# Mask pieces loaded to half the partitions, full-row mask matmuls in layer 1, two operations of each scan step on POOL

## The diff under test

A layer-0 mask piece is loaded to partitions 0 to 63 only and POOL copies it to the others. The small bf16 tables are loaded ahead of the rest, and the "spread" table on its own. In layer 1 ScalarE seeds four tiles of a chunk from a transposed byte mask, and the other three take one full-row matmul each with a matrix of 0.5. POOL makes layer 1's mask from bytes and the ternary weights; the sums of absolute weights come ahead of the units. The units are in another order, and five more are left for the time of the first maxima. The combining matmuls go among the last pair's chunks. POOL computes the decay product and adds the outer product in each scan step. The carries' first matmuls go ahead of their chain, each in a bank of its own.

```diff
+        MASKS_FIRST, MASKS_LATER = 3, [1, 3, 5, 7]
...
-                if k < ACH and (L == 0 or u % 3 < 2):
+                if k < ACH and (L == 0 or u != 2):
...
-            for i in range(4):
+            load_ctx(0)
+            sp.dma_start(cb[:, 0:512], cb_d[:, 0:512]).then_inc(ld_bf, 16)
+            for i in range(1, 4):
                 load_ctx(i)
-            sp.dma_start(cb[:, :], cb_d).then_inc(ld_bf, 16)
+            sp.dma_start(cb[:, CB["spread"]], cb_d[:, CB["spread"]]).then_inc(ld_spread, 16)
...
                 a, b = BW * piece, BW * (piece + 1)
-                for half in range(2):
-                    sp.dma_start(mask[64 * half:64 * half + 64, a:b], mask0_d[:, a:b]).then_inc(ld_mask[piece], 16)
+                sp.dma_start(mask[0:64, a:b], mask0_d[:, a:b]).then_inc(ld_mask[piece], 16)
...
-                    if L == 1 and i == 3:
-                        sp.wait_ge(x_ready, 1)
-                        for half in range(2):
-                            sp.dma_start(mask_lo[64 * half:64 * half + 64, 0:T // 2].bitcast(i32),
-                                         mask1_d).then_inc(ld_mask1, 16)
...
+                        sp.dma_start(seed1[:, :, :].rearrange("p t n -> p (t n)"), mask1T_d).then_inc(ld_seed1, 16)
                         sp.dma_start(rows[:, :], rows_d.broadcast_to([N, N_ROWS])).then_inc(ld_rest, 16)
                         sp.dma_start(w[:, W_EARLY:W_ALL], w_d[:, W_EARLY:W_ALL]).then_inc(ld_rest, 16)
+                if L == 0:
+                    sp.wait_ge(a_maxed, ACH * PAIRS)
+                    for half in range(2):
+                        sp.dma_start(mask[64 * half:64 * half + 64, T - T // 4:T].bitcast(i32), mask1_d).then_inc(ld_mask1, 16)
...
+            def double_mask(j):
+                for c in range(*MASK_GROUPS[j]):
+                    pool.wait_ge(ld_mask[c], 16)
+                    pool.tensor_copy(mask[UPPER, BW * c:BW * (c + 1)], mask[0:64, BW * c:BW * (c + 1)]).then_inc(m_doubled, 1)
+                    pool.wait_ge(m_doubled, c + 1)
+            double_mask(0)
+            double_mask(1)
             mask_rest(0)
             for j in range(len(MASK_GROUPS)):
+                if j + 2 < len(MASK_GROUPS):
+                    double_mask(j + 2)
...
             add_bias(0, "bo0")
+            pool.wait_ge(ld_mask1, 32)
+            for c in range(BCH):
+                pool.wait_ge(b_scored, BCH * (PAIRS - 1) + c + 1)
+                pool.tensor_scalar(mask_hm[:, BW * c:BW * (c + 1)], mask[:, T - T // 4:T].bitcast(u8)[:, BW * c:BW * (c + 1)],
+                                   -BIG, None, ALU.mult).then_inc(m1_ready, 1)
             ln_power(1)
             add_bias(1, "b_out")
             ln_power(2)
...
-            pair_values(1, range(PAIRS))
+            pair_values(1, range(2))
+            pool.wait_ge(once("w_inv"), 1)
+            for i, name in enumerate(("gate", "up", "down")):
+                link("pool", pool, pool.tensor_scalar(wtmp[:, 0, :], W(name), winv[:, i:i + 1], 0.5, ALU.mult, ALU.is_gt))
+                link("pool", pool, pool.tensor_scalar(wtmp[:, 1, :], W(name), winv[:, i:i + 1], -0.5, ALU.mult, ALU.is_lt))
+                pool.tensor_tensor(wq[:, i, :], wtmp[:, 0, :], wtmp[:, 1, :], ALU.subtract).then_inc(once("ternary"), 1)
+                pool.wait_ge(once("ternary"), i + 1)
+            pair_values(1, range(2, PAIRS))
             add_bias(3, "bo1")
             ln_power(4)
             pool.wait_ge(once("kk_sq"), 1)
             pool.tensor_tensor(head_inv, head_sum, mhalf[0:N, 0:H], ALU.pow).then_inc(once("kk_pow"), 1)
             pool.wait_ge(once("kk_pow"), 1)
+            decayed = once("decayed")
+            pool.wait_ge(once("vk_ready"), 1)
+            before = first
+            for s in range(STEPS):
+                if s:
+                    pool.wait_ge(once("stepped"), s)
+                pool.tensor_tensor(prod2, before, at(along[:, 1, :], s), ALU.mult).then_inc(decayed, 1)
+                pool.wait_ge(decayed, 2 * s + 1)
+                pool.tensor_tensor(prod2[:, :, 0, :], prod2[:, :, 0, :], at(vk, s, False), ALU.add).then_inc(decayed, 1)
+                pool.wait_ge(decayed, 2 * s + 2)
+                before = states[:, s, :, :, :]
...
-                more(L, ACH if L == 0 else 2)
...
-                more(L, UNITS - BEFORE_A - upto[0] if L == 0 else 0)
+                more(L, UNITS - BEFORE_A - upto[0] if L == 0 else 1)
...
                     tile_keys(L, p, c, i, start=(i == BANK), stop=False)
+                    u = wide[n % 2][:, 128 * i:128 * i + 128]
+                    t = slice(BW * c + 128 * i, BW * c + 128 * i + 128)
                     if L == 0:
-                        u = wide[n % 2][:, 128 * i:128 * i + 128]
                         j = 128 * (i - BANK)
-                        mm(u, mask_hm[:, BW * c + 128 * i:BW * c + 128 * i + 128], constb("rep"), start=False, stop=False)
+                        mm(u, mask_hm[:, t], constb("rep"), start=False, stop=False)
                         mm(u, mask_lo[:, CW * c + j:CW * c + j + 128], constb("rep"), start=False, stop=(i == BT - 1))
+                    else:
+                        mm(u, mask_hm[:, t], constb("half"), start=False, stop=(i == BT - 1))
             def pass_b_head(L, p, c):
-                g = PAIRS * L + p
-                n = BCH * g + c
-                if L == 0:
-                    pe.wait_ge(seeded, n + 1)
-                    for i in range(BANK):
-                        last = tile_keys(L, p, c, i, start=False, stop=True, seeded_bank=True)
-                else:
-                    for i in range(BANK):
-                        tile_keys(L, p, c, i, start=(i == 0), stop=False)
-                    for j in range(BANK):
-                        for i, half in ((j, 0), (j + BANK, 64)):
-                            if i < BT:
-                                t = slice(128 * (BT * c + i), 128 * (BT * c + i) + 128)
-                                last = mm(wide[n % 2][:, 128 * i:128 * i + 128], mask_hm[half:half + 64, t],
-                                          constb("rep")[half:half + 64, :], start=False,
-                                          stop=(i in (BANK - 1, BT - 1)))
+                n = BCH * (PAIRS * L + p) + c
+                pe.wait_ge(seeded, n + 1)
+                for i in range(BANK):
+                    last = tile_keys(L, p, c, i, start=False, stop=True, seeded_bank=True)
                 last.then_inc(b_scored, 1)
...
-                pe.wait_ge(evac["act"], UNITS)
+            def prime(L):
+                e, n = evac_count(L, UNITS - 1)
+                pe.wait_ge(evac[e], n)
...
-                if L == 0:
-                    prime()
+                prime(L)
...
+                        if p + 1 == PAIRS and c >= 3:
+                            combine(L, range(4 * (c - 3), min(4 * (c - 2), H - 2)))
...
-                            combine(L, range(0, H - 2))
...
-            more(1, 5)
+            more(1, 3)
...
-            more(1, 1)
...
-            more(1, 3)
+            more(1, 2)
...
-            more(1, 3)
+            more(1, 2)
...
-            for c in range(SEGS - 1):
-                u = bank[c % 2][:, 0:128]
-                if c >= 2:
-                    pe.wait_ge(once("carry"), c - 1)
-                last = mm(u, bdU[:, c, :], ident, start=True, stop=(c == 0))
-                if c:
-                    pe.wait_ge(once("carry"), c)
-                    last = mm(u, bdP[:, c - 1, :], carryT[:, c - 1, :], start=False, stop=True)
-                last.then_inc(once("carried"), 1)
+            mm(carry_bank(0), bdU[:, 0, :], ident, start=True, stop=True).then_inc(once("carried"), 1)
+            pe.wait_ge(once("along"), len(ORDER))
+            for c in range(1, 6):
+                mm(carry_bank(c), bdU[:, c, :], ident, start=True, stop=False)
+            for c in range(1, SEGS - 1):
+                pe.wait_ge(once("carry"), c)
+                mm(carry_bank(c), bdP[:, c - 1, :], carryT[:, c - 1, :], start=False,
+                   stop=True).then_inc(once("carried"), 1)
+                if c == 1:
+                    mm(carry_bank(6), bdU[:, 6, :], ident, start=True, stop=False)
...
+                act.wait_ge(m_doubled, MASK_GROUPS[j][1])
...
+            def seed(L, n):
...
-                    if n >= 2:
+                    if n >= BCH * PAIRS * L + 2:
                         act.wait_ge(exped, n - 1)
+                    held = (seed0, seed1)[L][:, BANK * c:BANK * c + BANK, :]
                     A(wide[n % 2][:, 0:128 * BANK].rearrange("p (t h q) -> p t h q", t=BANK, h=2),
-                      seed0[:, BANK * c:BANK * c + BANK, :].unsqueeze(2).broadcast_to([128, BANK, 2, N]),
-                      ACT.Copy).then_inc(seeded, 1)
+                      held.unsqueeze(2).broadcast_to([128, BANK, 2, N]), ACT.Copy,
+                      scale=1.0 if L == 0 else -BIG).then_inc(seeded, 1)
...
-                if L == 0:
```

(99 more changed lines are left out.)

9 lines of the change are left out of this document (removed).

## The program it belongs to

```python
def cross(x, ctx, mask):            # 16 heads of 8; x: 64x128, ctx: 6272x128
    q, k, v = heads(x @ Wq.T + bq), heads(ctx @ Wk.T + bk), heads(ctx @ Wv.T + bv)
    s = q @ k.T / sqrt(8) + mask    # layer 0: float mask added; layer 1: masked keys get -inf
    return merge(softmax(s) @ v) @ Wo.T + bo
x = x + cross(layernorm(x), ctx, mask0)
x = x + self_attention(layernorm(x))
x = x + routed_ffn(layernorm(x))
x = x + cross(layernorm(x), ctx, mask1)
# the scan, per head, S is 8x8, 64 steps:
#   S = S * exp(w_t) + (S @ a_t) b_t^T + v_t k_t^T ;  o_t = S @ r_t
x = x + rwkv(layernorm(x))
x = x + ternary_ffn(layernorm(x))
```

## Baseline

| what | before |
|---|---|
| time, 3 runs | 413.28, 413.78, 409.70 us |
| the profiled execution | 413.03 us, span 411.3 us, mean granted PE clock 0.868 |
| PE, busy | 323.0 us (79%) |
| VectorE (DVE), busy | 251.5 us (61%) |
| ScalarE (ACT), busy | 195.5 us (48%) |
| POOL, busy | 43.8 us (11%) |
| chain that ended last, by engine | PE 60%, DVE 17%, DMA 9%, issue 5%, ACT 4% |
| DMA moved | 41.94 MB |

### Profiler output for the unedited kernel

The page is one execution under the profiler, slowest core; times in us unless marked ns, Lnnn a source line. Parts: engine busy times, 40 slices in busy tenths (PEclk is TensorE's granted clock), DMA queues, the critical chain, the costliest instruction groups (busy, mean ns, idle before and its releaser), DMA issues.

```text
span 411.3 us, 9706 instructions
## 1 busy us (share of the span) xinstructions
PE 323.0 (79%) x3911; PEld 224.0 (54%) x3911; DVE 251.5 (61%) x822; ACT 195.5 (48%) x272; POOL 43.8 (11%) x48
## 2 busy tenths in 40 slices
PE   3578978999999999887776988999999994705521
PEld 1235836777777778545462555666666763304400
DVE  5178287787887744342339576787777304796266
ACT  2147617788788886268850224445545640200000
POOL 5006350000000100000001000000001000200200
PEclk9999978999999999579997579999999995675555
DMA  7999799555253002524359215234530000000000
GB/s 254 335 310 306 242 259 261 117 106 108 67 120 69 3 2 71 145 67 138 115 146 198 54 26 119 59 89 94 119 71 2 2 3 0 1 0 2 0 0 3
DMA packets 19244, 41.94 MB, mean 102 GB/s; under 512 B 2688, under 2 KB 13696, under 8 KB 19072
## 3 DMA queue, kind: packets, MB, share of 16 engines
q1 hardware_dynamic: 19200, 41.33, 38.5%
HBM read 31.65 MB, written 9.67 MB: 100 GB/s over the span
## 4 chain that ended last, share of the span: by engine, by line
PE 60%; DVE 17%; DMA 9%; issue 5%; ACT 4%; SPq 3%; POOL 1%; DVEq 0%; POOLq 0%; ACTq 0%
PE outb L726 13%; PE bank L644 11%; PE wide L661 9%; DMA keys<-key_parts 4%; PE wide L702 4%; PE wide L563 3%; PE wide L566 3%; DVE junk L1139 3%; DMA cb<-in_tables_bf 3%; PE wide L684 2%; PE wide L685 2%; PE wide L581 2%; SPq L404 2%; DMA key_parts<-keys 1%; PE wide L885 1%
## 5 line engine op out<-in xcount | busy, mean ns | idle before, releaser
L1004 ACT ACTIVATE probs<-wide 128x896 f32<-128x896 f32 x112 | 102.0, 913 | 87.7 <-PE wide L702 67.4
L661 PE MATMUL wide<-qstack,keys 99*128 99x128 bf16 x784 | 95.2, 225 | 0.0
L644 PE MATMUL bank<-keys,qstack 96*128 96x448 bf16 x224 | 84.9, 380 | 12.1 <-DVE cmax L1139 9.0
L1139 DVE CUSTOM_DVE_ANT_0 junk<-bank,mask 128x448 bf16<-128x448 f32 x112 | 66.5, 623 | 19.3 <-PE bank L644 17.6
L1139 DVE CUSTOM_DVE_ANT_0 junk<-bank,mask_hm 128x448 bf16<-128x448 f32 x112 | 65.6, 622 | 17.5 <-PE bank L644 16.6
L661 PEld LDWEIGHTS wide<-qstack,keys 99*128 99x128 bf16 x784 | 65.5, 100 | 18.2 <-issue 4.5
L726 PE MATMUL outb<-probs,vpair 128*18 128x128 f32 x1568 | 62.1, 282 | 0.9 <-ACT probs L1004 0.8
L726 PEld LDWEIGHTS outb<-probs,vpair 128*18 128x18 f32 x1568 | 44.5, 100 | 8.8 <-issue 1.9
L644 PEld LDWEIGHTS bank<-keys,qstack 96*128 96x128 bf16 x224 | 22.1, 99 | 34.8 <-DVE cmax L1139 19.9
L990 ACT ACTIVATE wide<-seed 128x512 f32<-128x512 f32 x56 | 33.6, 601 | 6.9 <-PE wide L711 5.2
L505 POOL COPY vpair<-values 128x784 f32<-128x784 f32 x16 | 13.5, 841 | 183.3 <-PE outb L726 169.1
(11 more groups left out here) (268 smaller groups left out, 376.3 us busy)
## 6 DMA issues: line engine op xcount, KB each, us to landing
key_parts<-kparts SPq DMA_DIRECT2D x14, 336.0 KB, 2.9
keys<-key_parts SPq DMA_DIRECT2D x14, 336.0 KB, 4.6
keys<-key_parts SPq DMA_DIRECT2D x16, 252.0 KB, 3.9
mask<-in_mask SPq DMA_DIRECT2D x14, 224.0 KB, 12.4
keys<-key_parts SPq DMA_DIRECT2D x14, 224.0 KB, 5.0
ctxT<-in_ctxT SPq DMA_DIRECT2D x3, 896.0 KB, 8.1
key_parts<-keys SPq DMA_DIRECT2D x8, 336.0 KB, 4.3
keys<-key_parts SPq DMA_DIRECT2D x16, 168.0 KB, 3.9
```

The costliest lines, as they stand in the source:

```text
L644: mm(bank[a % 2][:, 0:AW], qstack[0:QK, p, :], keys[kb][0:QK, a * AW:(a + 1) * AW], start=True, stop=True).then_inc(a_scored, 1)
L661: return mm(wide[n % 2][:, 128 * i:128 * i + 128], keys[g % KEY_BUFS][0:QKM, t], qstack[0:QKM, p, :], start=start, stop=stop, skip_group_c ...
L1004: A(probs[n % PROB_BUFS][:, :], wide[n % 2][:, 0:BW], ACT.Exp).then_inc(exped, 1)
L1139: V.tensor_tensor_reduce(out=junk[:, a % 2, :], in0=bank[a % 2][:, 0:AW], in1=m[:, a * AW:(a + 1) * AW], scale=1.0, scalar=-3e38, op0=ALU. ...
```

## A guess before measuring

The prediction took DMA as the bound before the first attention, ScalarE as busy between the attentions and PE as full in layer 1's scored stretch. Gains of 6 + 5 + 10 + 1.5 + 2 = 24.5 us gave 389 us, range 379 to 402.

## Timing with the edit

Faster: a run takes 5.6% less time than it did.

The changed kernel took 388.81 us (median of 4 runs, 386.88 to 389.56), the kernel before 411.49 us beside it (4 runs, 409.61 to 413.78): a ratio of 0.944, 95% interval 0.937 to 0.951, or 22.7 us less. The profiled execution of the change took 386.88 us (span 385.1), its shortest; that of before 413.03 us (span 411.3).

What follows compares the result with a forecast made beforehand.

Steps and rivals of the forecast that it cites:

- Layer 1's chunks: Layer 1's scored stretch, bound by PE: fewer mask matmuls save 0.12 us per chunk, 7 us, with VectorE becoming the near limit.
- The ternary work that leaves VectorE: Layer 1's scored stretch: taking the ternary work from VectorE gains 3 us.
- The stage between the attentions: Between the attentions: less ScalarE work and five value units moved behind the first maxima, which get longer; net gain 5 us.
- ScalarE's relief: Between the attentions: the mask conversion and weight sums leave busy ScalarE, 5.6 us in the trace, part of the net 5 us.
- The start: Before the first attention, bound by DMA: 1.57 MB less mask loading gains 6 us, the earlier table load included.
- The combining matmuls: Each layer's last pair: moving them among its matmuls gains 1.5 us, half counted because PE is nearly full there.
- The scan: Scan steps: two of VectorE's six operations go to POOL and it hardly moves, a gain of 0 to 1 us.
- The carry chain: The carry chain, with its first matmuls issued ahead: a gain of 1.5 us.
- The strongest way to the other side: POOL's mask conversion holds up the norm, 7 us more, and the start gains nothing: about 420 us; slower given 0.04.

## Afterwards

### Why the prediction came out right, and where its steps did not

The forecast was 389 us and 388.81 us was measured. But by stage its terms were off by up to 5.5 us each, and they cancelled; that the sum met the time is luck. (The profiles, which the stages are read from, differ by 26.2 us, the medians by 22.7.)

The main cause of the gain is layer 1's scored stretch (from its first row maximum to its last saved pair), which went from 113.1 to 97.6 us in the profiles, 15.5 us less. Putting the half-row mask matmuls back (and taking the seeds out) made the kernel take 398.87 us instead of 388.81 and that stretch 10.3 us longer. Of these, 5.8 us lie in the seven pairs behind the first saved one, where four profiles of kernels with the same code there agree within 0.03 us. The other 4.6 lie on the way to the first saved pair, where the same four differ by 2.3 us (18.6 to 21.0) and in PE's granted clock (0.72 to 0.85, where 1.00 is full speed). In the seven later pairs the change gained 9.1 us in all: 5.8 by the mask matmuls, and 3.3 in the first two of them, which took 28.6 us before and 25.3 in the changed kernel with half rows, as VectorE no longer makes the ternary weights there. The second source is the stage between the attentions and the first maxima behind it.

- **Layer 1's chunks, forecast 0.12 us each, 7 us in all: 0.134 us each at full clock.** Two pairs (14 chunks) take 23.43 us after the change, and 25.31 both before it and with the half rows back. That PE was the bound and that ScalarE's seeds fit (20.67 us busy of 23.43) was as forecast. The size was luck. The forecast divided the busy time of all half-row matmuls (22.9 us) by 56 chunks and took 0.41 us for their price, against 0.18 after; it then halved the saving, as VectorE would become the limit. But that busy time also holds overlap with other matmuls: after the change it is 25.9 us, with less than half the matmuls. On the chain of waits the seven took 0.33 us and the three take 0.18, and VectorE is busy only 18.65 of the 23.43 us. What the forecast left out is the clock: the way to the first saved pair took 23.2 us with the half rows at a clock of 0.72, and 18.6 without them at 0.85. The half rows account for 2.2 of these 4.6 us; the rest is not shown to be theirs, since with only the old order of the units put back, and full rows, that way took 21.0 us, at 0.72 as well.
- **The ternary work that leaves VectorE, forecast 3 us: 2.0 to 4.6 us.** With it (and the scan's two operations) back on VectorE the stretch was 4.6 us longer. Of these, 2.0 us lie in the two pairs behind the first saved one and stand clear; the other 2.5 lie on the way there, within what like code differs by. The engine was the right one: each of its two comparisons takes 0.48 us there and the subtraction 0.69, three times over, and the maxima wait behind them.
- **The stage between the attentions, forecast net 5 us with the longer maxima: 10.5 us in the two profiles.** Of that, 5.1 us are clock, not work: the kernel before, with one load moved, did the same 177 matmuls in 40.83 us at a clock of 1.00, against 45.97 us at 0.85 in its own profile. Against that run the two stages together went from 55.2 to 50.3 us, 4.9 us, close to the forecast, but not by its steps. It named ScalarE's relief, 5.6 us of work by its reading (the rows have 6.0 us for the mask conversion and 2.4 for the sums). The unit order is worth 5.9 us in the stage and costs 2.4 us in the maxima (the kernel took 394.57 us with the old order), 3.5 us net; the relief adds 1.4 us in the stage under the old order (40.83 us against 39.40, both at a clock of 1.00). Under the new order the relief is worth 4.5 us (393.28 us with ScalarE's work put back), but in the first maxima, where VectorE would wait for the sums of weights, not in the stage that the forecast named.
- **The start, forecast 6 us: 0.7 us.** This step failed; 0.7 us is less than profiles of like code differ by there (76.4 to 79.5 us). The forecast took the DMA engines' busy share for the bound and divided bytes by bandwidth. What bound PE was the order of the queue: the third pair's keys stood behind 2.5 MB of weights needed much later and landed 17.9 us after their issue. Layer 0's queries were ready 4.3 us sooner, and this turned into a wait of 3.1 us for those keys and a stretch at the lower clock. With the weights' load issued behind the keys, the first pair was saved 4.85 us sooner and the kernel took 382.72 us; the same move in the kernel before saved its first pair only 0.3 us sooner. So the gain of 5 us was there, and hidden. The Trainium skill says in "DMA: Bandwidth & Descriptors" (Queues, rings and completion order) that each DMA engine takes descriptors of a ring in order; by that rule the keys wait for the weights, and these runs agree: 17.9 us to landing behind them, and no wait of PE for keys with the weights issued later.
- **The combining matmuls, forecast 1.5 us: nothing that can be seen.** Layer 0's scored stretch became 0.4 us longer, PE being full there. Layer 1's last pair took 9.95 us before, and 9.93 in the changed kernel with the half rows back, where the combining matmuls have their new place.
- **The scan, forecast 0 to 1 us of gain: 0.95 us of loss.** The scan took 12.03 us with POOL's two operations and 11.08 with them back on VectorE. POOL's product takes 0.49 us and its addition 0.42, where VectorE's product takes 0.29 and its addition 0.21, and its independent operations followed each other by 0.21. A step went from 1.39 to 1.53 us, and VectorE waits 0.27 us of it for POOL. The Trainium skill ("GPSIMD Engine Reference", 4.1 Engine selection) puts POOL at about half of VectorE's speed for operations with two inputs; the trace has 0.49 against 0.29 us for the same product.
- **The carry chain, forecast 1.5 us: 1.6 us, but mostly clock.** From the scan's end to the joined reads it took 13.13 us before and 11.57 after, at clocks of 0.50 and 0.65. In the run with the scan on VectorE, which has the new carries at 0.50, it took 12.73 us: 0.4 us is the new order's. The stage from layer 1's last saved pair to the end, which holds the scan and the carries and for which the forecast counted 2 us, took 72.44 us in both profiles.

The strongest way to the other side was POOL's mask conversion holding up the norm behind it, 7 us. The conversion takes 2.45 us a chunk and the norm did wait, some 0.5 us longer. But the conversion starts while layer 0's last pair is still being scored, and the stage took 33.49 us with it on POOL and 33.43 with it back on ScalarE.

### What to carry to other kernels

When a stage's DMA engines are full, ask which transfer the next engine waits for and what stands ahead of it in its queue, before dividing bytes by bandwidth: moving one load of 2.5 MB behind the keys made this kernel's median 6 us shorter (4.85 us in the profile's start), where saving 1.57 MB gave 0.7 us. Price matmuls in a stretch bound by PE by the chain of waits (here 0.33 us against 0.18 a chunk), not by dividing their group's busy time, which holds overlap. A helper engine paid here where its result is wanted tens of microseconds later (ternary weights, 2.0 to 4.6 us) and cost where it is wanted within the same step (the scan, 0.95 us). Before pricing a stage from two profiles, look how far profiles of like code agree in it.

### What the hardware showed that was not expected

- The clock that PE is granted is worth microseconds in stages where PE is not full: the same 177 matmuls took 45.97 us at 0.85 and 40.83 us at 1.00. A stage's gain can thus be taken from two profiles only where their clocks agree. Where the clock was 1.00, as in layer 1's later pairs, seven pairs of like code took 78.96 to 78.98 us in four profiles.
- A wait of 3.1 us of PE for keys was followed by a stretch at its lower level (matmuls 0.11 us apart instead of 0.06), so that the wait cost more than its length. Before the change a wait of 1.1 us at the same place had no such stretch behind it.
- On POOL, an operation with one tensor input is not always quick: a comparison of 512 elements took 2.00 us there and 0.48 us on VectorE, and a conversion of 896 bytes to bf16 took 2.45 us, where a copy of 896 fp32 elements took 0.93 us.
